# A third v buffer, a moved group norm product, a later normalisation and no split taps in softmax steps

## The chip, the cores and the metric

The kernel runs on one core of one Trainium2 chip. The metric is the device time of one launch in microseconds (us); less is better. All data are float32.

## What is computed

The input `x` has 4 images of 192 channels and 64x64 pixels. The result is `x` plus an attention branch on the group-normalised `x`:

```python
x = x + conv_ref(gn(x), ...)                  # gn: 32 groups of 6 channels

# conv_ref, cut
x_norm = layernorm_c(x, ln1_w, ln1_b)         # over the 192 channels of a pixel
q = dwconv3x3(conv1x1(x_norm, wq), dwq)       # the same for k and v
q, k, v = (t.reshape(B, 8, 24, H * W) for t in (q, k, v))
q = q / max(norm(q, axis=-1), 1e-12)          # k likewise
attn = softmax(einsum('bndl,bnel->bnde', q, k) * scale, axis=-1)
out = einsum('bnde,bnel->bndl', attn, v).reshape(B, C, H, W)
return layernorm_c(out, ln2_w, ln2_b)
```

## The kernel before

**Chunks and steps.** Each image is cut into 4 chunks of 16 rows (1024 pixels), so there are 16 chunks (`CH`), numbered through. The 192 channels lie as 64 partitions times 3 groups, with the two halves of a chunk's pixels on the two halves of the 128 partitions. A software pipeline runs over steps `d` from -3 to 17. In step `d` the depthwise products of chunk `d` (`d0 d1 d2`), their transposes (`T0` to `T2`) and the Gram product (`gram`) are made, the 1x1 convs of chunk `d+2` (`c0` to `c2` for q and k, `c3` for the first 128 channels of v, `c4` for the other 64 channels of v for two chunks at once, in odd steps), the layer norm sums of chunks `d+2` (`var`) and `d+3` (`mean`), and the output of chunk `d-4`. Outputs are made for two chunks at a time (`o0` to `o2`), in even steps. Steps 4, 8, 12 and 16 are softmax steps: an image's Gram matrix is then complete, and norms, softmax and turned attention (`n`, `rk`, `at`) are made.

**Orders written by hand.** The strings `EVEN`, `ODD`, `SOFT` and `ORDERS` list the tokens of a step; `tokens` turns them into (what, number, chunk). TensorE issues them in this order, and ScalarE follows it, evacuating each product. Three PSUM slots are used in turn for the tokens of `RING`; one bank, `stat`, for those of `STAT`. A token waits until the bank or slot before it has been read. `vo` and `mo` are `var` and `mean` with an output's sum of squares in the same go (`two_sums`). `gm` and `gv` are the two small products of an image's group norm; the steps with `gn_at(d)` (1, 5, 9) prepare image `(d + 3) // 4`.

**VectorE** has its own order, in the loop at the end of its block. It does the depthwise taps of v, which TensorE does for q and k only: `full_tap` for 128 channels of chunk `d` (nine taps, `n` 0 to 8, tile `vt` from `Yv[0]`), and `split_tap` for the other 64 channels of two chunks (nine taps, tile `vs` from `Yv[1]`), spread over the steps by `split_taps`. `tap_pair(d, n)` issues a full tap and the split tap that goes with it. The first tap of a row of nine is a `tensor_scalar` (L892), the others are `scalar_tensor_tensor` (L895), each waiting for the one before it in its row. Further: `sum_squares` (L865, L867), `normalise` (L887: multiply `z` by ScalarE's `rstd`, L572), `center` (L882: subtract the mean), `statistics` (L831), the group norm's stages 0 to 5 (L838 to L857), `scale_output` (L942, needs ScalarE's output factor, L593), `add_residual` (L950). In an even step that is not a softmax step the order is: sum of squares, statistics, tap pair 0, tap pair 1, `normalise(d+2)`, tap pairs 2 to 8, `center(d+3)`, `scale_output(d-4)`, `sum_squares(d+3)`, `add_residual(d-4)`.

**ScalarE** normalises by group (`affine`, L558), squares (`square(d+3)`, L564, issued just ahead of the evacuation of `c3`; it waits for `center(d+3)`), evacuates (`evacuate_v` into `Yv[0]`, L648 to L654; `evacuate_split`, L661 to L668; outputs L698 and their squares L704), and makes the factors (L570, L572 for `rstd`; L590, L593 for the output).

**GpSimd** adds the three groups of `z` (`sum_g`, L503, L505) and the outputs' squares in even steps (`sum_out`, L493, L496). **SyncE** issues all loads, the stores and the copies of `Yq` into `P3` that the depthwise products read.

Of the kernel before, what the change touches and what calls it, by code (L numbers as in the profile page):

```python
# [16 lines left out]
R = 16  # L17
# [48 lines left out]
SOFT = "n d0 rk var d1 at T0 d2 o0 T1 o1 c0 T2 o2 c1 c2 mo gram c3"  # L66
# [12 lines left out]
def tokens(d):  # L79
# [6 lines left out]
    for word in ORDERS.get(d, SOFT if soft_at(d) else ODD if d % 2 else EVEN).split():  # L86
# [4 lines left out]
                 "gm": (d + 3) // 4, "gv": (d + 3) // 4, "n": d // 4 - 1, "rk": d // 4 - 1, "at": d // 4 - 1}[what]  # L91
# [5 lines left out]
        if in_range(c) and (what not in ("gm", "gv") or gn_at(d)):  # L97
            found.append((what, n, c))
# [24 lines left out]
def split_taps(d):  # L123

    m, last = d // 2, d // 2 % 2
    if d % 2 == 0:
        return [(m - 1, n) for n in range(6, 9) if m > 0 and last] + [(m, n) for n in range(3 if last else 2)]
    return [(m, n) for n in (range(3, 9) if last else range(2, 6))]


def build(nc, x, wq, wk, wv, dwq, dwk, dwv, scale, ln1_w, ln1_b, ln2_w, ln2_b, out):
    ctx = ExitStack()
    with ctx:
# [38 lines left out]
        Yv = [sb("Yv0", [128, 2, R + 2, PW]), sb("Yv1", [128, 2, R + 2, PW])]  # L172
# [347 lines left out]
        def _(act):  # L520
# [83 lines left out]
            def evacuate(tok):  # L604
# [5 lines left out]
                if t == NQ:  # L610
                    if c >= 2:
                        act.wait_ge(vt_done, c - 1)
                    if c % 4 > 0:
                        act.wait_ge(evac_done, conv_n(c - 1, t))
                    evacuate_v(c, b, ps, bcol)
# [28 lines left out]
            def evacuate_v(c, b, ps, bcol):  # L644
                y, inner = Yv[0], slice(1, 1 + W)
                rows = ps[:, :].rearrange("p (r w) -> p r w", w=W)
                if c % 4 == 0:
                    nc.scalar.activation(y[:, b, 0, inner], zrow[:, 0:W], ACT.Copy)  # L648
                else:
                    nc.scalar.activation(y[:, b, 0, inner], y[:, 1 - b, R, inner], ACT.Copy)  # L650
                    nc.scalar.activation(y[:, 1 - b, R + 1, inner], rows[:, 0, :], ACT.Identity, bias=bcol)
# [139 lines left out]
        def _(dve):  # L791
# [106 lines left out]
            def full_tap(d, n):  # L898
# [8 lines left out]
                tap(Yv[0][:, d % 2, dh:dh + R, dw:dw + W], vt_of(d).rearrange("p (r w) -> p r w", w=W),  # L907
# [16 lines left out]
            def tap_pair(d, n):  # L924

                full_tap(d, n)
                at = n - 7 if soft_at(d) else n
                if 0 <= at < len(split_taps(d)):
                    split_tap(*split_taps(d)[at])
# [139 lines left out]
            for d in range(CH):  # L1069
# [16 lines left out]
                else:  # L1086
                    if ln and not (d % 2 == 1 and d > 4):
                        sum_squares(d + 2)
                    if gn:
                        for stage in range(1, 4):  # L1090
                            group_norm((d + 3) // 4, stage)
# [3 lines left out]
                if gn_at(d + 1):  # L1095
                    group_norm((d + 4) // 4, 0)
                if not soft:
                    tap_pair(d, 1)
                    if ln:
                        normalise(d + 2)  # L1100
                for n in range(1, ROUNDS + 1):
                    if gn and n in (1, 2):
                        group_norm((d + 3) // 4, 3 + n)
                    if d == CH - 1 and n in (5, 6, 7):
                        softmax(B - 1, n - 5)
                    if n > 1 or soft:
# [3 lines left out]
                if d % 2 == 0 and 0 <= d - 4 < CH - 6:  # L1110
                    scale_output(d - 4)
                    if in_range(d + 3):
                        sum_squares(d + 3)
                    add_residual(d - 4)
# [315 lines left out]
```

## Time and profile before

| | |
|---|---|
| median of 3 runs | 620.65 us (616.66, 620.65, 621.69) |
| profiled execution | 620.58 us, span 618.7 us |
| busy: TensorE, VectorE, ScalarE, GpSimd | 547.2, 487.5, 434.8, 81.7 us |
| VectorE: full taps into `vt` (L895), 120 instructions | 168.2 us, 1402 ns each |
| VectorE: split taps into `vs` (L895), 56 instructions | 83.9 us, 1498 ns each |
| mean granted clock of TensorE | 0.942 of full speed |

The span runs from the first to the last instruction. Busy time is the sum of an engine's instructions; idle time in front of an instruction is put down to the last thing that it waited for. In the rows below PE is TensorE, DVE is VectorE, ACT is ScalarE and POOL is GpSimd.

### The profile page before, as it was taken

Reading aid. Unit: us, or ns where it says so; the run is one execution under the profiler, and the core shown is the slowest. Engines: PE = TensorE matmul, PEld = TensorE weight load, DVE = VectorE, ACT = ScalarE, POOL = GpSimd, SP = SyncE. Lnnn points to the kernel's source line nnn. Section 1 sums busy time; section 2 is a strip of 40 time slices with the busy share of each in tenths; the row PEclk is TensorE's granted clock in tenths of the full one; section 3 lists DMA queues with packets and bytes.
Section 4 is the critical chain, followed back from the end, with each engine's and each line's share of the span. In section 5 each row is a group of like instructions: output and inputs, shape, how many; then the busy total and the mean of one; then the engine's idle time right before and its main releaser. Section 6 shows DMA issues by size and latency. Waiting matters only on the chain.

```text
span 618.7 us, 14179 instructions
## 1 busy us (share of the span) xinstructions
PE 547.2 (88%) x5668; PEld 279.0 (45%) x5668; DVE 487.5 (79%) x542; ACT 434.8 (70%) x956; POOL 81.7 (13%) x94
## 2 busy tenths in 40 slices
PE   2889898998989989999888989999969999897991
PEld 1643355554544445255444355255535365564220
DVE  2694398998977879869987879769977479798656
ACT  1436596897864979688845989688944997884561
POOL 3000020210200502050200503050200500000000
PEclk9669899999998989999988999999997999999895
DMA  9528499789946789679988177666767157874256
GB/s 196 92 64 211 108 204 201 156 169 208 199 113 144 144 197 212 167 171 208 214 168 216 45 185 198 144 180 164 201 153 194 45 139 201 231 192 106 52 153 153
DMA packets 86440, 100.53 MB, mean 162 GB/s; under 512 B 13604, under 2 KB 63336, under 8 KB 86376
## 3 DMA queue, kind: packets, MB, share of 16 engines
q1 hardware_dynamic: 85680, 99.19, 69.0%
q8 instruction: 45, 0.74, 0.5%
q10 hardware_dynamic: 696, 0.45, 0.4%
q14 instruction: 19, 0.16, 0.1%
HBM read 35.11 MB, written 12.58 MB: 77 GB/s over the span
## 4 chain that ended last, share of the span: by engine, by line
DVE 42%; PE 24%; issue 16%; ACT 12%; POOL 2%; DMA 2%; SPq 1%; DVEq 0%; ACTq 0%; POOLq 0%
DVE vt L895 15%; DVE vs L895 9%; PE slot L1245 7%; PE slot L1309 3%; PE slot L1261 3%; DVE z L882 3%; PE stat L1198 3%; DVE xr L950 2%; DVE z L887 2%; DVE ow L942 2%; DMA z<-in_x_dram 2%; PE slot L1313 2%; DVE z L895 2%; DVE xs L895 1%; PE slot L1277 1%
## 5 line engine op out<-in xcount | busy, mean ns | idle before, releaser
L1245 PE MATMUL slot<-z,wT 64*128 64x512 f32 x768 | 180.3, 609 | 5.7 <-DVE z L887 5.3
L895 DVE SCALAR_TENSOR_TENSOR vt<-Yv,dw_v,vt 128x1024 f32<-128x1024 f32 x120 | 168.2, 1402 | 1.9
L1245 PEld LDWEIGHTS slot<-z,wT 64*128 64x128 f32 x768 | 71.7, 189 | 90.5 <-issue 81.9
L1261 PE MATMUL slot<-P,wdw 64*32 64x256 f32 x3072 | 101.1, 401 | 1.2 <-issue 1.1
L895 DVE SCALAR_TENSOR_TENSOR vs<-Yv,dw_v,vs 128x1024 f32<-128x1024 f32 x56 | 83.9, 1498 | 5.5 <-ACT Yv L668 5.5
L1261 PEld LDWEIGHTS slot<-P,wdw 64*32 64x32 f32 x3072 | 57.8, 112 | 46.0 <-issue 31.7
L679 ACT ACTIVATE acc<-acc 128x256 f32<-128x256 f32 x168 | 67.9, 425 | 0.0
L724 ACT ACTIVATE acc<-slot 128x1024 f32<-128x1024 f32 x48 | 48.9, 1018 | 17.7 <-PE slot L1261 17.6
L639 ACT ACTIVATE Yq<-slot,bias 128x512 f32<-128x512 f32 x96 | 60.7, 691 | 0.0
L503 POOL TENSOR_TENSOR gsum<-z 128x512 f32<-128x512 f32 x13 | 21.0, 1616 | 283.3 <-ACT z L558 283.3
L564 ACT ACTIVATE sq<-z 128x1536 f32<-128x1536 f32 x16 | 23.7, 1481 | 45.8 <-DVE z L882 45.8
L1277 PE MATMUL slot<-ident,acc 128*128 128x128 f32 x384 | 52.9, 281 | 2.9 <-ACT acc L724 2.8
L1277 PEld LDWEIGHTS slot<-ident,acc 128*128 128x128 f32 x384 | 41.8, 142 | 26.5 <-issue 20.0
L732 ACT ACTIVATE qkT<-slot 128x1024 f32<-128x1024 f32 x48 | 49.0, 1021 | 5.2 <-PE slot L1277 5.1
L1289 PEld LDWEIGHTS gs<-qkT 128*96 128x96 f32 x512 | 45.4, 165 | 10.6 <-issue 9.3
L1289 PE MATMUL gs<-qkT 128*96 128x96 f32 x512 | 46.7, 249 | 1.1 <-ACT qkT L732 1.1
L887 DVE TENSOR_TENSOR z<-z,rstd 128x1536 f32<-128x1536 f32 x16 | 28.5, 1778 | 20.3 <-ACT rstd L572 20.3
L1309 PE MATMUL slot<-vt,attn_t 128*64 128x512 f32 x168 | 41.1, 610 | 2.1 <-ACT Yv L654 2.0
L679 ACT ACTIVATION_READ_ACCUMULATOR acc<-acc 128x1 f32 x168 | 35.2, 209 | 0.0
L882 DVE TENSOR_TENSOR z<-z,stat 128x1536 f32<-128x1536 f32 x16 | 28.0, 1749 | 7.9 <-PE stat L1209 4.5
L831 DVE BATCH_NORM_STATS2 bn<-xs 128x6 f32<-128x512 f32 x36 | 22.4, 678 | 6.5 <-DMA xs<-in_x_dram 6.5
L505 POOL TENSOR_TENSOR gsum<-gsum,z 128x512 f32<-128x512 f32 x13 | 26.4, 2029 | 1.0
(198 smaller groups left out, 658.9 us busy)
## 6 DMA issues: line engine op xcount, KB each, us to landing
P<-Yq SPq DMA_DIRECT2D x384, 132.0 KB, 3.4
z<-in_x_dram SPq DMA_DIRECT2D x30, 384.0 KB, 5.8
xr<-in_x_dram SPq DMA_DIRECT2D x26, 384.0 KB, 7.0
xs<-in_x_dram SPq DMA_DIRECT2D x24, 384.0 KB, 5.8
out_dram<-xr SPq DMA_DIRECT2D x24, 384.0 KB, 5.7
qkT<-in_x_dram SPq DMA_DIRECT2D x4, 384.0 KB, 6.5
out_dram<-qkT SPq DMA_DIRECT2D x4, 384.0 KB, 4.2
xr<-in_x_dram SPq DMA_DIRECT2D x6, 128.0 KB, 11.1
```

What stands on the lines that cost most here:

```text
L639: last = nc.scalar.activation(planes(t, b, x * (2 * PLANE + QP), [[PLANE + 1, 2], [QP, K2], [1, 32]]), ps[:, :].rearrange("p (a x c y) -> ...
L679: last = nc.scalar.activation(spare, acc[t][:, p], ACT.Square, accum_out=nsq[:, 4 * t + 2 * (p % 2) + p // 2, c % 4:c % 4 + 1])
L724: nc.scalar.activation(acc[t][:, :, :].rearrange("p a b -> p (a b)"), slot_of(tok)[:, :], ACT.Copy).then_inc(devac_done, 1)
L732: nc.scalar.activation(qkT[:, :, :, 128 * t:128 * t + 128].rearrange("p k q x -> p (k q) x"), slot_of(tok)[:, :].rearrange("p (r x) -> p r ...
L882: nc.vector.tensor_tensor(zb[:, :, :], zb[:, :, :], spread(stat[:, :]), ALU.subtract).then_inc(t_done, 1)
L887: nc.vector.tensor_tensor(zb[:, :, :], zb[:, :, :], spread(rstd[:, :]), ALU.mult).then_inc(z_done, 1)
L895: nc.vector.scalar_tensor_tensor(out=o, in0=src, scalar=wcol, in1=o, op0=ALU.mult, op1=ALU.add).then_inc(done if n == ROUNDS else step, 1)
L1245: last = nc.tensor.matmul(dst[:, HN * j:HN * j + HN], wT[half(j), g, 128 * t:128 * t + 128], zb[half(j), g, :], start=(g == 0), stop=(g == ...
L1261: last = nc.tensor.matmul(dst[32 * k:32 * k + 32, at:at + PX], wdw[half(h), NG * t + g, dd, :], P3[half(h), t, g, :].rearrange("p (a e) -> ...
L1277: last = nc.tensor.transpose(at, acc[t][:, 2 * h + r, 128 * k:128 * k + 128], ident[:, :])
L1289: last = nc.tensor.matmul(gs[0:P, P * h:P * h + P], q, kk, start=(d % 4 == 0 and k == 0 and pos == 0 and h == 0), stop=(d % 4 == 3 and k = ...
L1309: nc.tensor.matmul(dst[half(j), HN * i:HN * i + HN], attn_t[:, b, cols], v_tile[:, HN * j:HN * j + HN], start=True, stop=False, tile_posit ...
```

## The change

Four edits.

1. `Yv[0]` gets a third buffer. The evacuation of v for chunk `c` waits for the taps of chunk `c - 3` instead of `c - 2`, and buffers go by `c % 3`.
2. The token `gm` of images 2 and 3 moves from the head of `ODD` to the tail of `SOFT`; VectorE's stages 1 to 3 of that group norm move from the beginning of steps 5 and 9 to the end of steps 4 and 8, ahead of `add_residual`. Image 1 keeps its place (step 1).
3. `split_taps` is empty for softmax steps. The two split taps that steps 4, 8 and 12 did beside full taps 7 and 8 are done in steps 5, 9 and 13, which now do split taps 0 to 5 beside full taps 0 to 5 (before: 2 to 5 beside 0 to 3).
4. In even steps with an output that are not softmax steps (6 and 10; step 14 has no `normalise`), `normalise(d+2)` is issued behind tap pair 3 instead of tap pair 1.

```diff
--- before.py
+++ after.py
@@ -63,7 +63,7 @@
 
 EVEN = "o0 o1 o2 d0 var d1 T0 d2 T1 c0 T2 c1 c2 mo gram c3"
 ODD = "gm d0 vo d1 gv T0 d2 T1 c0 T2 c1 c2 mean gram c3 c4"
-SOFT = "n d0 rk var d1 at T0 d2 o0 T1 o1 c0 T2 o2 c1 c2 mo gram c3"
+SOFT = "n d0 rk var d1 at T0 d2 o0 T1 o1 c0 T2 o2 c1 c2 mo gram c3 gm"
 ORDERS = {
     -3: "mean",
     -2: "var@0 mean@1 c0 c1 c2 var@1 c3",
@@ -88,13 +88,15 @@
         what, n = (name[0], int(name[1])) if name[-1].isdigit() else (name, 0)
         usual = {"o": d - 4, "ovar": d - 4, "d": d, "T": d, "gram": d, "c": d + 2, "var": d + 2, "mean": d + 3,
                  "vo": d + 2, "mo": d + 3,
-                 "gm": (d + 3) // 4, "gv": (d + 3) // 4, "n": d // 4 - 1, "rk": d // 4 - 1, "at": d // 4 - 1}[what]
+                 "gm": (d + 4) // 4, "gv": (d + 3) // 4, "n": d // 4 - 1, "rk": d // 4 - 1, "at": d // 4 - 1}[what]
         c = int(at) if at else usual
         if name == "c4" and c % 2 == 0:
             continue
         if what in ("vo", "mo") and not in_range(d - 4):
             what = {"vo": "var", "mo": "mean"}[what]
-        if in_range(c) and (what not in ("gm", "gv") or gn_at(d)):
+        if what == "gm" and not (d == 1 or soft_at(d) and gn_at(d + 1)) or what == "gv" and not gn_at(d):
+            continue
+        if in_range(c):
             found.append((what, n, c))
     return found
 
@@ -123,9 +125,11 @@
 def split_taps(d):
 
     m, last = d // 2, d // 2 % 2
+    if soft_at(d):
+        return []
     if d % 2 == 0:
-        return [(m - 1, n) for n in range(6, 9) if m > 0 and last] + [(m, n) for n in range(3 if last else 2)]
-    return [(m, n) for n in (range(3, 9) if last else range(2, 6))]
+        return [(m - 1, n) for n in range(6, 9) if m > 0] + [(m, n) for n in range(3 if last else 2)]
+    return [(m, n) for n in (range(3, 9) if last else range(2 if d == 1 else 0, 6))]
 
 
 def build(nc, x, wq, wk, wv, dwq, dwk, dwv, scale, ln1_w, ln1_b, ln2_w, ln2_b, out):
@@ -169,7 +173,7 @@
 
         Yq = sb("Yq", [128, NQ, 2, 4 * PLANE])
         P3 = sb("P3", [128, NQ, NG, RUN])
-        Yv = [sb("Yv0", [128, 2, R + 2, PW]), sb("Yv1", [128, 2, R + 2, PW])]
+        Yv = [sb("Yv0", [128, 3, R + 2, PW]), sb("Yv1", [128, 2, R + 2, PW])]
         acc = [sb(f"acc{t}", [128, 4, PX]) for t in range(NQ)]
         vt = sb("vt", [128, 5, N])
         vs = sb("vs", [128, 2, N])
@@ -608,11 +612,11 @@
                 ps = slot_of(tok)
                 bcol = bias[:, t:t + 1]
                 if t == NQ:
-                    if c >= 2:
-                        act.wait_ge(vt_done, c - 1)
+                    if c >= 3:
+                        act.wait_ge(vt_done, c - 2)
                     if c % 4 > 0:
                         act.wait_ge(evac_done, conv_n(c - 1, t))
-                    evacuate_v(c, b, ps, bcol)
+                    evacuate_v(c, ps, bcol)
                     return
                 if t == SPLIT:
                     if c > 3:
@@ -641,14 +645,14 @@
                                                 ACT.Identity, bias=bcol)
                 last.then_inc(evac_done, 1)
 
-            def evacuate_v(c, b, ps, bcol):
-                y, inner = Yv[0], slice(1, 1 + W)
+            def evacuate_v(c, ps, bcol):
+                y, b, prior, inner = Yv[0], c % 3, (c - 1) % 3, slice(1, 1 + W)
                 rows = ps[:, :].rearrange("p (r w) -> p r w", w=W)
                 if c % 4 == 0:
                     nc.scalar.activation(y[:, b, 0, inner], zrow[:, 0:W], ACT.Copy)
                 else:
-                    nc.scalar.activation(y[:, b, 0, inner], y[:, 1 - b, R, inner], ACT.Copy)
-                    nc.scalar.activation(y[:, 1 - b, R + 1, inner], rows[:, 0, :], ACT.Identity, bias=bcol)
+                    nc.scalar.activation(y[:, b, 0, inner], y[:, prior, R, inner], ACT.Copy)
+                    nc.scalar.activation(y[:, prior, R + 1, inner], rows[:, 0, :], ACT.Identity, bias=bcol)
                 if c % 4 == 3:
                     nc.scalar.activation(y[:, b, R + 1, inner], zrow[:, 0:W], ACT.Copy)
                 nc.scalar.activation(y[:, b, 1:1 + R, inner], rows, ACT.Identity, bias=bcol).then_inc(evac_done, 1)
@@ -904,7 +908,7 @@
                         dve.wait_ge(o_mm, 3 * ((d - 5) // 2) + 3)
                 t = OUTER[n - 1] if n else CENTER
                 dh, dw = TAPS[t]
-                tap(Yv[0][:, d % 2, dh:dh + R, dw:dw + W], vt_of(d).rearrange("p (r w) -> p r w", w=W),
+                tap(Yv[0][:, d % 3, dh:dh + R, dw:dw + W], vt_of(d).rearrange("p (r w) -> p r w", w=W),
                     dw_v[:, 0, t:t + 1], n, 8 * d, tap_step[0], vt_done)
 
             def split_tap(m, n):
@@ -924,9 +928,8 @@
             def tap_pair(d, n):
 
                 full_tap(d, n)
-                at = n - 7 if soft_at(d) else n
-                if 0 <= at < len(split_taps(d)):
-                    split_tap(*split_taps(d)[at])
+                if n < len(split_taps(d)):
+                    split_tap(*split_taps(d)[n])
 
             def copied(q):
 
@@ -1086,23 +1089,26 @@
                 else:
                     if ln and not (d % 2 == 1 and d > 4):
                         sum_squares(d + 2)
-                    if gn:
+                    if d == 1:
                         for stage in range(1, 4):
-                            group_norm((d + 3) // 4, stage)
+                            group_norm(1, stage)
                     if stats_of(d):
                         statistics(stats_of(d))
                     tap_pair(d, 0)
                 if gn_at(d + 1):
                     group_norm((d + 4) // 4, 0)
+                late = d % 2 == 0 and not soft and 0 <= d - 4 and ln
                 if not soft:
                     tap_pair(d, 1)
-                    if ln:
+                    if ln and not late:
                         normalise(d + 2)
                 for n in range(1, ROUNDS + 1):
                     if gn and n in (1, 2):
                         group_norm((d + 3) // 4, 3 + n)
                     if d == CH - 1 and n in (5, 6, 7):
                         softmax(B - 1, n - 5)
+                    if late and n == 4:
+                        normalise(d + 2)
                     if n > 1 or soft:
                         tap_pair(d, n)
                 if d % 2 == 0 and in_range(d + 3):
@@ -1111,6 +1117,9 @@
                     scale_output(d - 4)
                     if in_range(d + 3):
                         sum_squares(d + 3)
+                    if gn_at(d + 1):
+                        for stage in range(1, 4):
+                            group_norm((d + 4) // 4, stage)
                     add_residual(d - 4)
                 elif 0 <= d - 4 < CH - 6:
                     finish(d - 4)
```

## Rows read from the trace of the kernel before

**Rows 1.** The page, chain that ended last: share of the span by engine.
```profile
DVE 42%; PE 24%; issue 16%; ACT 12%; POOL 2%; DMA 2%; SPq 1%; DVEq 0%; ACTq 0%; POOLq 0%
```

**Rows 2.** Waits, whole span: engine, line, releaser: us in total, times, longest.
```profile
DVE z L887 <- ACT rstd L572: 20.3, 8, 5.9
...
DVE ow L942 <- ACT gsum L593: 8.8, 3, 3.1
DVE vs L892 <- PE slot L1313: 8.6, 3, 5.6
```

**Rows 3.** Timeline, DVE, end of step 4: start, us, instruction, [idle before].
```profile
215.65 1.75 DVE L882 TENSOR_TENSOR z<-z,stat 128x1536 f32<-128x1536 f32 x1 [0.53 <-PE stat L1209]
220.46 1.76 DVE L942 TENSOR_TENSOR ow<-ow,gsum 128x1536 f32<-128x1536 f32 x1 [3.05 <-ACT gsum L593]
```

**Rows 4.** Timeline, DVE, step 5.
```profile
225.45 0.15 DVE L842 TENSOR_REDUCE gm<-stat 128x1 f32<-128x3 f32 x1
...
226.10 0.16 DVE L851 TENSOR_TENSOR gm<-mv,gm 128x3 f32<-128x3 f32 x1
...
235.97 1.28 DVE L895 SCALAR_TENSOR_TENSOR vs<-Yv,dw_v,vs 128x1024 f32<-128x1024 f32 x1
237.17 2.30 DVE L895 SCALAR_TENSOR_TENSOR vt<-Yv,dw_v,vt 128x1024 f32<-128x1024 f32 x1
...
241.60 6.56 DVE L895 SCALAR_TENSOR_TENSOR vt<-Yv,dw_v,vt 128x1024 f32<-128x1024 f32 x5
...
251.93 1.75 DVE L882 TENSOR_TENSOR z<-z,stat 128x1536 f32<-128x1536 f32 x1
```

**Rows 5.** Timeline, DVE, steps 6 and 7.
```profile
268.91 1.94 DVE L887 TENSOR_TENSOR z<-z,rstd 128x1536 f32<-128x1536 f32 x1 [5.86 <-ACT rstd L572]
...
274.36 0.74 DVE L892 TENSOR_SCALAR vs<-Yv,dw_v 128x1024 f32<-128x1024 f32 x1
...
287.34 1.75 DVE L942 TENSOR_TENSOR ow<-ow,gsum 128x1536 f32<-128x1536 f32 x1
...
311.63 3.91 DVE L895 SCALAR_TENSOR_TENSOR vt<-Yv,dw_v,vt 128x1024 f32<-128x1024 f32 x3
```

**Rows 6.** Timeline, POOL, steps 4 to 6.
```profile
206.73 3.35 POOL L493 TENSOR_TENSOR osq<-osq 128x1024 f32<-128x1024 f32 x1
...
237.06 1.33 POOL L503 TENSOR_TENSOR gsum<-z 128x512 f32<-128x512 f32 x1 [2.39 <-ACT z L558]
...
263.25 2.36 POOL L493 TENSOR_TENSOR osq<-osq 128x1024 f32<-128x1024 f32 x1 [22.65 <-ACT osq L704]
266.87 2.37 POOL L496 TENSOR_TENSOR osq<-osq 128x1024 f32<-128x1024 f32 x1 [1.26 <-ACT osq L704]
```

**Rows 7.** Timeline, ACT, step 6.
```profile
253.71 1.48 ACT L564 ACTIVATE sq<-z 128x1536 f32<-128x1536 f32 x1 [5.79 <-DVE z L882]
...
265.70 1.02 ACT L704 ACTIVATE osq<-slot 128x1024 f32<-128x1024 f32 x1 [1.52 <-POOL osq L493]
...
274.52 0.26 ACT L627 ACTIVATE Yq<-zrow 128x66 f32<-128x66 f32 x1 [0.20 <-PE slot L1245]
...
285.65 0.63 ACT L593 ACTIVATE gsum<-gsum 128x512 f32<-128x512 f32 x1
```

**Rows 8.** Timeline, PE, steps 5, 6 and 13.
```profile
225.70 1.12 PE L1209 MATMUL stat<-sq,mean_bd 64*64 64x512 f32 x2 [2.22 <-issue]
...
271.63 2.85 PE L1245 MATMUL slot<-z,wT 64*128 64x512 f32 x12
...
511.56 2.85 PE L1245 MATMUL slot<-z,wT 64*128 64x512 f32 x12 [0.90 <-DVE z L887]
```

**Rows 9.** Windows: PE, PEld, DVE, ACT, POOL busy; clock; DMA share; GB/s.
```profile
225.40:227.70 2.30, 2.00 (x16) 0.42 (x24) 2.20 (x8) 0.00 (x0) 0.00 (x0) 0.53 0.83 178
```

**Rows 10.** Timeline, DVE, head of step 14.
```profile
528.13 0.75 DVE L892 TENSOR_SCALAR vt<-Yv,dw_v 128x1024 f32<-128x1024 f32 x1 [1.51 <-ACT Yv L654]
531.89 1.28 DVE L895 SCALAR_TENSOR_TENSOR vs<-Yv,dw_v,vs 128x1024 f32<-128x1024 f32 x1 [3.01 <-ACT Yv L668]
```

## The prediction, made before the changed kernel was run

> **What bounds the kernel now.** I read the chain of work that ended last first: VectorE holds 42% of it, more than TensorE and ScalarE together [rows 1], so VectorE's order decides most steps. Then the list of waits: where VectorE stands still, it waits for ScalarE's layer norm factor before `normalise` (L887), for ScalarE's output factor before `scale_output` (L942), and, before the first split tap (L892, tile `vs`), for TensorE's output product [rows 2]. These three are what the change is aimed at. The timeline then tells which kind of step is bound by what; the reader should compare start times, not busy shares.
>
> *Softmax step 4* (steps 8 and 12 repeat it). VectorE's `center` waits 0.53 us for a TensorE product and `scale_output` then 3.05 us for ScalarE's factor (L593) [rows 3]; over the three softmax steps the second wait is 8.8 us [rows 2]. VectorE is idle near the end of these steps; taking work from it there gains nothing.
>
> *Odd step 5.* From the end of step 4 to `center` at 251.93 VectorE runs on, from instruction to instruction [rows 4], and ScalarE waits 5.79 us for that `center` before it can square [rows 7]. VectorE sets this step; whatever is added to it is paid.
>
> *Even step 6.* ScalarE starts with that square at 253.71 and works on with hardly a wait (1.52 us for GpSimd at 265.70, 0.20 us for TensorE at 274.52) until the output factor is done at 285.65 + 0.63 = 286.28 [rows 7]. VectorE waits 5.86 us at `normalise` (268.91) and starts `scale_output` at 287.34, only 1.06 us after that factor is ready [rows 5, 7]. So of what VectorE saves in step 6 at most 1.06 us reaches the end. Step 10 repeats step 6; the waits there are alike.
>
> **Part 1, third v buffer.** ScalarE's copy of v for chunk d+2 no longer waits for the taps of chunk d, but of chunk d-1. In ScalarE's order `square(d+3)` stands directly ahead of that copy, and it waits for `center(d+3)`, which VectorE issues behind all taps of step d. The wait taken away is always met already. Only step 13 has no such square, and there the copy's conv starts at 511.56 and is TensorE's own pace [rows 8]. Cost and gain 0. A few more columns in two set-up memsets of GpSimd lie ahead of a start that waits for input. If the square were moved, this cover would go, but it is not.
>
> **Part 2, group norm product.** The token `gm` goes from the head of an odd step's list to the tail of the list before it: TensorE's order is the same. Only VectorE's three stages (four instructions, from 225.45 to 226.26, 0.8 us) move ahead of `add_residual`, some 2 us earlier [rows 4]. Their sum on VectorE does not change; the residual, and so the store on SyncE's queue and the copies queued behind it, come 0.8 us later; those copies feed the next step's products. TensorE's two-sum product waits 2.22 us for the first of those instructions (it frees the statistics bank) [rows 8]; it starts some 2 us sooner. What is late next is `normalise(7)`, behind two tap pairs of VectorE, so the convs start at most 0.5 us sooner and nothing reaches `center`. Value 0; bounds 0 and -0.5 a step.
>
> **Part 3, split taps.** Two taps of each of pairs 2, 4 and 6 go from softmax steps 4, 8, 12 to odd steps 5, 9, 13. In the softmax step the gain is 0 (the two waits above grow instead); at most 8.6 us if VectorE set these ends [rows 2]. In the odd step: today five full taps stand alone after the last pair, 6.56 us; then two of them alternate with split taps, 4 x 1.20 (pitch, 235.97 to 237.17) and three stand alone, 3.91 us as in step 7: 8.71, so +2.15 [rows 4, 5]. The first split tap is now the plain product (0.74) where an accumulating one (1.28) stood: -0.54 [rows 4, 5]. Sum +1.6 us in steps 5 and 9. In step 13 TensorE waits 0.90 us for `normalise` [rows 8], which comes 0.54 sooner, and VectorE has slack (1.51 and 3.01 us waiting for ScalarE at the head of step 14) that takes the 1.6 [rows 10]: -0.5 there.
>
> **Part 4, late normalisation in steps 6 and 10.** Two tap pairs, 3 x 1.20 + 0.66 = 4.3 us, now fill the 5.86 us in which VectorE waits. The question is GpSimd, which in just that gap adds squares: 2.36 us from 263.25 and 2.37 us from 266.87, while VectorE stands still [rows 6]. Where VectorE works beside it, the same 1024-wide addition takes 3.35 us (206.73) [rows 6]. And a tap issued at 237.17, with a GpSimd addition running from 237.06 to 238.39, takes 2.30 us [rows 4, 6]: it ends 1.2 us after the addition, as if it had begun only then. So these two engines take turns. Bounds for the price to the taps in the gap: 0 (no collision), about 1.0 each for two taps (as at 237.17), or the whole of both additions. I take the last, since the rows show turns and these additions are longer.
>
> On step 6's old clock: tap 263.0 to 264.2; first addition, asked for at 263.25, 264.2 to 266.5; two taps to 268.9; second addition (asked for about 267.8, ScalarE's square being 0.93 late) to 271.3; last tap to 271.95; `normalise` 271.95 to 273.65. ScalarE's factor, 0.93 later, is ready at 269.8, so VectorE, not ScalarE, is now last there. The conv that began at 271.63 [rows 8] begins at about 273.7, +2.07. ScalarE waited 0.20 us for it at 274.52 and runs on from there to the output factor [rows 7]: 286.28 becomes 288.35, and `scale_output` 287.34 becomes 288.4, +1.06. `center` moves forward and waits for its mean.
>
> The rule behind this is in the Trainium skill, "SBUF — State Buffer", section "Who interferes with whom": a VectorE instruction with two inputs in SBUF and a GpSimd instruction that reads SBUF share a port as an exclusive lock, and the second to issue blocks until the first is through. The trace agrees (3.35 against 2.36 us, 2.30 against 1.28) [rows 4, 6]. By that rule the sum is the one here; by 1.0 us for each of two taps the whole would be +2.5 us.
>
> **Sum.** Parts 3 and 4 add in steps 5 and 6, since ScalarE, GpSimd and VectorE of step 6 all start from `center` of step 5: 1.6 + 1.06 = 2.66, the same in steps 9 and 10: 5.3; step 13 -0.5. Together +4.8 us. Bounds of an even step with its odd one: without collision the factor is ready as before plus 1.6, less the slack of 1.06: +0.55; with it +2.66. The profiled execution took 620.58 us (span 618.7), the median is 620.65: 620.6 + 4.8 = 625.4.
>
> **Rivals.** *No collision, edits nearly cancel.* The taps slip between GpSimd's additions: 2 x 0.55 - 0.5 = +0.6, 621.2. For it: the first addition is asked for only 0.25 us after the gap begins, so a small shift reorders them. Against: a shift changes the order, not the sum of turns.
>
> *TensorE's clock falls.* In step 5 TensorE idled 2.22 us and then ran its product at a granted clock of 0.53, near the lower (1.2 GHz) of its two levels [rows 8, 9]. The change makes its stops in steps 6 and 10 longer (copy of v 1.6 us later; about 1 us ahead of the conv). If the conv at 271.63 runs at half clock, its 2.85 us [rows 8] double and lie on ScalarE's path: +2.85 in each of two steps, 631.1; in one, 628.2. Against: at present stops of about 1 us pass without it; it decides only if the stop ahead of the conv is what costs the clock.
>
> *Faster: VectorE sets the end of the even steps.* If the output factor (L593) is ready before VectorE is done with `center`, the 4.3 us filled in are all gained: 1.6 - 4.3 = -2.7, twice, and -0.5: 614.7. For it: VectorE holds most of the chain [rows 1]. Against: the factor is only 1.06 us ahead today, so it decides only if ScalarE's chain gets 3 us shorter, for which it has only waits of 1.7 us [rows 7].
>
> *The change does nothing* is covered by the first rival for parts 1 and 2.
>
> **How the numbers follow.** Forecast (+4.8) 0.52; no collision 0.20; clock 0.16; faster 0.12. The likeliest gives 625.4. The three runs lie from 4.0 below to 1.0 above the median. The range begins at 621.2 - 4.0 = 617 and ends at 628.2 + 1.0 = 629; left out are the faster case (0.12) and the clock in both steps (0.08). A difference under 1%, 6.2 us, is about what a measurement of this kernel cannot tell from none. Slower than 626.9: a quarter of the forecast and nearly all of the clock case, 0.28. Faster than 614.4: half of its case and a little for runs that lie low, 0.10. Within: 0.62.
>
> **What would show it.** Right: in steps 6 and 10 the first GpSimd addition takes about 3.3 us and a tap beside it 2 us or more; the wait at L887 there is near 0, `scale_output` waits instead for L593; odd steps 5 and 9 are 1.6 us longer from `scale_output` to `scale_output`; the softmax steps' waits for L593 do not shrink; the square (L564) in steps 5 and 9 waits longer. Wrong: softmax steps that get shorter (part 3), a copy of v that starts ahead of its square's `center` (part 1), or a `scale_output` of step 6 less than 1 us later than today counted from step 5's `center` (part 4). The forecast falls if ScalarE's chain in step 6 is shorter than 32 us.

## The result, and the profile after

| | before | after |
|---|---|---|
| median of 20 runs each | 619.86 us (616.05 to 622.09) | 624.0 us (622.25 to 627.9) |
| after / before | | 1.0074, 95% interval 1.0055 to 1.0092 |
| profiled execution | 620.58 us, span 618.7 | 622.72 us, span 620.9 |

By the ratio the change costs 4.6 us (3.4 to 5.7; the two medians lie 4.1 apart), where +4.8 was forecast. The kernel is slower by 0.7%, which is small, but the interval does not reach zero.

The page of the changed kernel, busy time first, then the chain by engine:

```profile
PE 545.3 (88%) x5668; PEld 279.1 (45%) x5668; DVE 494.7 (80%) x542; ACT 434.9 (70%) x956; POOL 83.9 (14%) x94
...
DVE 38%; PE 26%; issue 14%; ACT 13%; DMA 3%; SPq 2%; POOL 2%; ACTq 0%; DVEq 0%; POOLq 0%
```

VectorE's share of the chain fell from 42% to 38% [rows 1] and its busy time rose by 7 us: there are as many taps, but they take longer. The list of waits says where the waits went:

```profile
ACT sq L568 <- DVE z L886: 48.3, 9, 8.2
...
DVE z L886 <- PE stat L1218: 18.6, 3, 9.6
...
DVE ow L945 <- ACT gsum L597: 14.0, 5, 3.0
...
DVE z L891 <- ACT rstd L576: 7.5, 6, 2.6
```

Two of the three waits aimed at shrank or left the list: `normalise` for `rstd` from 20.3 to 7.5 us, the first split tap for TensorE from 8.6 us to nothing [rows 2]. They came back elsewhere: `center` now waits 18.6 us for TensorE's mean, where it waited 4.5, and `scale_output` 14.0 instead of 8.8 us for ScalarE's factor. (Lines of the new kernel: `center` L886, `normalise` L891, taps L896 and L899, `scale_output` L945, output factor L597, GpSimd's additions L497 and L500.)

VectorE's timeline shows each of these, step 4 (213 to 220), step 5 (226 to 252), step 6 (262 to 288) and the head of step 14:

```profile
213.33 1.76 DVE L886 TENSOR_TENSOR z<-z,stat 128x1536 f32<-128x1536 f32 x1 [4.49 <-PE stat L1218]
218.13 1.76 DVE L945 TENSOR_TENSOR ow<-ow,gsum 128x1536 f32<-128x1536 f32 x1 [3.04 <-ACT gsum L597]
...
226.31 0.74 DVE L896 TENSOR_SCALAR vs<-Yv,dw_v 128x1024 f32<-128x1024 f32 x1
...
243.51 3.91 DVE L899 SCALAR_TENSOR_TENSOR vt<-Yv,dw_v,vt 128x1024 f32<-128x1024 f32 x3
...
251.19 1.75 DVE L886 TENSOR_TENSOR z<-z,stat 128x1536 f32<-128x1536 f32 x1
...
262.22 1.28 DVE L899 SCALAR_TENSOR_TENSOR vt<-Yv,dw_v,vt 128x1024 f32<-128x1024 f32 x1
263.41 3.38 DVE L899 SCALAR_TENSOR_TENSOR vs<-Yv,dw_v,vs 128x1024 f32<-128x1024 f32 x1
266.72 1.27 DVE L899 SCALAR_TENSOR_TENSOR vt<-Yv,dw_v,vt 128x1024 f32<-128x1024 f32 x1
267.91 2.87 DVE L896 TENSOR_SCALAR vs<-Yv,dw_v 128x1024 f32<-128x1024 f32 x1
270.70 1.75 DVE L891 TENSOR_TENSOR z<-z,rstd 128x1536 f32<-128x1536 f32 x1
...
287.18 1.76 DVE L945 TENSOR_TENSOR ow<-ow,gsum 128x1536 f32<-128x1536 f32 x1 [2.41 <-ACT gsum L597]
...
534.15 1.28 DVE L899 SCALAR_TENSOR_TENSOR vs<-Yv,dw_v,vs 128x1024 f32<-128x1024 f32 x1 [2.48 <-ACT Yv L672]
```

In step 4 `center` waits 4.49 us where it waited 0.53, and then `scale_output` 3.04 us where it waited 3.05 [rows 3]: the removed split taps became waiting. In step 6 `normalise` waits for nothing, but two of the taps issued ahead of it are stretched. GpSimd in step 6 shows by what:

```profile
262.50 3.21 POOL L497 TENSOR_TENSOR osq<-osq 128x1024 f32<-128x1024 f32 x1 [24.78 <-ACT osq L708]
266.97 3.26 POOL L500 TENSOR_TENSOR osq<-osq 128x1024 f32<-128x1024 f32 x1 [1.26 <-ACT osq L708]
```

Each of its two additions has VectorE at work beside it and takes 3.2 us instead of 2.36 [rows 6]; the tap beside each takes 3.38 or 2.87 instead of 1.28 or 0.74. ScalarE and TensorE then carry the delay to the end of the step:

```profile
252.97 1.48 ACT L568 ACTIVATE sq<-z 128x1536 f32<-128x1536 f32 x1 [6.54 <-DVE z L886]
...
265.81 1.02 ACT L708 ACTIVATE osq<-slot 128x1024 f32<-128x1024 f32 x1 [2.38 <-POOL osq L497]
...
275.40 0.26 ACT L631 ACTIVATE Yq<-zrow 128x66 f32<-128x66 f32 x1 [0.98 <-PE slot L1254]
...
286.52 0.63 ACT L597 ACTIVATE gsum<-gsum 128x512 f32<-128x512 f32 x1
```

```profile
272.50 2.85 PE L1254 MATMUL slot<-z,wT 64*128 64x512 f32 x12 [0.70 <-DVE z L891]
```

Counted from step 5's `center`, the conv starts 21.31 us later (before 19.70, [rows 4, 8]), the factor is ready at 35.96 (before 34.35, [rows 4, 7]) and `scale_output` starts at 35.99 (before 35.41, [rows 4, 5]): 1.61 us of delay, of which 1.06 is swallowed because `scale_output` used to come that long after its factor.

**Where the time went**, from starts on VectorE in the two profiles (4 to 5 and 8 to 9 from `scale_output` to `scale_output`, 5 to 6 and 9 to 10 from `center` to `scale_output`, 12 to 14 from `scale_output` to the first split tap):

| us | step 4 to 5 | 8 to 9 | 5 to 6 | 9 to 10 | 12 to 14 |
|---|---|---|---|---|---|
| before | 27.62 | 25.85 | 35.41 | 35.41 | 31.38 |
| after | 29.21 | 27.44 | 35.99 | 36.01 | 30.85 |
| difference | +1.59 | +1.59 | +0.58 | +0.60 | -0.53 |

That makes +3.8. In these two profiles softmax steps 4, 8 and 12, from the `center` of the step ahead to their `scale_output`, differ by -1.74, +1.44 and -0.66; with these -1.0 and -0.6 from work ahead of step 3's `center` the sum is +2.3, and the profiled executions differ by +2.14. That is less than the 4.1 between the medians because the profiled execution of before lies 0.7 us above its median and that of the changed kernel 1.3 us below. Step 4's 1.74 goes with TensorE's clock, and no single edit decides it (last section).

### The profile page after: what moved, and what is told of

Same layout as the page of the kernel before. It is cut to its first block, busy times and chain, and to the rows that moved or that the text cites. A ratio compares the mean times of both kernels' runs of the same rounds, so it can differ in the third digit from the quotient of the medians.

```text
span 620.9 us, 14179 instructions
## 1 busy us (share of the span) xinstructions
PE 545.3 (88%) x5668; PEld 279.1 (45%) x5668; DVE 494.7 (80%) x542; ACT 434.9 (70%) x956; POOL 83.9 (14%) x94
## 4 chain that ended last, share of the span: by engine, by line
DVE 38%; PE 26%; issue 14%; ACT 13%; DMA 3%; SPq 2%; POOL 2%; ACTq 0%; DVEq 0%; POOLq 0%
DVE vt L899 12%; DVE vs L899 8%; PE slot L1254 5%; PE slot L1318 5%; PE slot L1270 4%; ACT acc L683 3%; DVE z L886 2%; DVE xr L953 2%; PE slot L1322 2%; PE stat L1207 2%; DVE ow L945 2%; DMA P<-Yq 2%; SPq L392 2%; ACT Yq L643 2%; DVE z L891 2%
## 5 line engine op out<-in xcount | busy, mean ns | idle before, releaser
L899 DVE SCALAR_TENSOR_TENSOR vt<-Yv,dw_v,vt 128x1024 f32<-128x1024 f32 x120 | 172.2, 1435 | 1.8
L1270 PE MATMUL slot<-P,wdw 64*32 64x256 f32 x3072 | 99.5, 393 | 1.2 <-issue 1.2
L899 DVE SCALAR_TENSOR_TENSOR vs<-Yv,dw_v,vs 128x1024 f32<-128x1024 f32 x56 | 84.8, 1515 | 4.9 <-ACT Yv L672 4.9
L886 DVE TENSOR_TENSOR z<-z,stat 128x1536 f32<-128x1536 f32 x16 | 28.0, 1749 | 22.0 <-PE stat L1218 18.6
L891 DVE TENSOR_TENSOR z<-z,rstd 128x1536 f32<-128x1536 f32 x16 | 28.0, 1752 | 7.5 <-ACT rstd L576 7.5
L562 ACT ACTIVATE z<-z,gn_b,gn_a 128x1536 f32<-128x1536 f32 (+1 forms) x15 | 24.4, 1635 | 4.4 <-DVE gn_b L861 4.4
```

Source lines behind the costliest of these rows:

```text
L886: nc.vector.tensor_tensor(zb[:, :, :], zb[:, :, :], spread(stat[:, :]), ALU.subtract).then_inc(t_done, 1)
L891: nc.vector.tensor_tensor(zb[:, :, :], zb[:, :, :], spread(rstd[:, :]), ALU.mult).then_inc(z_done, 1)
L899: nc.vector.scalar_tensor_tensor(out=o, in0=src, scalar=wcol, in1=o, op0=ALU.mult, op1=ALU.add).then_inc(done if n == ROUNDS else step, 1)
L1270: last = nc.tensor.matmul(dst[32 * k:32 * k + 32, at:at + PX], wdw[half(h), NG * t + g, dd, :], P3[half(h), t, g, :].rearrange("p (a e) -> ...
```

## The experiments

All times are ratios to the kernel before with their 95% intervals; the microseconds are that share of 620.

**Each edit alone, and my own center_first.** Edit 4 alone is the new place of `normalise`:

```diff
+                late = d % 2 == 0 and not soft and 0 <= d - 4 and ln
-                    if ln:
+                    if ln and not late:
                         normalise(d + 2)
...
+                    if late and n == 4:
+                        normalise(d + 2)
```

(In the diffs of this section `...` marks left-out lines.)

> The kernel before with the fourth edit alone: normalise behind tap pair 3 in steps 6 and 10. My theory: two taps now take turns with the two GpSimd additions, each addition takes about 3.2 us instead of 2.36, and from center of step 5 to scale_output of step 6 it is 36.0 us (before 35.4); odd step 5 keeps its 27.6 us from scale_output to scale_output. Time +1.2 us in all. Rival (VectorE sets the end of the even steps): 35.4 - 4.3 = 31.1 us, time -8 us.

1.0034 (1.0009 to 1.006), +2.1 us. Steps 5 to 6 and 9 to 10 took 35.98 and 36.01, the odd steps 27.66 and 25.72: the +0.58 belongs to edit 4 alone.

Edit 3 alone is the new `split_taps`, whose list each step takes from tap 0:

```diff
+    if soft_at(d):
+        return []
...
-        return [(m - 1, n) for n in range(6, 9) if m > 0 and last] + ...
+        return [(m - 1, n) for n in range(6, 9) if m > 0] + ...
-    return [(m, n) for n in (range(3, 9) if last else range(2, 6))]
+    return [(m, n) for n in (range(3, 9) if last else range(2 if d == 1 else 0, 6))]
```

> The kernel before with the third edit alone: no split taps in softmax steps. My theory: step 5 from scale_output to scale_output 29.2 us (before 27.6), step 9 likewise, from scale_output of step 12 to the first accumulating split tap of step 14 30.9 us (before 31.4); softmax steps no shorter but for TensorE's clock, their waits for the output factor stay about 3 us; step 6 keeps 35.4 us. Time +2.7 us. Rival (the softmax steps are set by VectorE): softmax steps up to 2.9 us shorter each, time -4 us or more.

1.0076 (1.0049 to 1.0104), +4.7 us, more than expected. The steps agree with the reasons (29.22, 27.44, and 30.85 at the end: +1.60, +1.59, -0.53) and step 10 adds 0.20: 2.85. Its profiled execution, 623.26 us, lies 2.68 above that of before (620.58), which agrees with the steps. The rest of the 4.7 is in none of the steps of its profile that edit 3 touches; what it is stays open.

Edits 1 and 2 alone, their two main lines:

```diff
-SOFT = "n d0 rk var d1 at T0 d2 o0 T1 o1 c0 T2 o2 c1 c2 mo gram c3"
+SOFT = "n d0 rk var d1 at T0 d2 o0 T1 o1 c0 T2 o2 c1 c2 mo gram c3 gm"
...
-        Yv = [sb("Yv0", [128, 2, R + 2, PW]), sb("Yv1", [128, 2, R + 2, PW])]
+        Yv = [sb("Yv0", [128, 3, R + 2, PW]), sb("Yv1", [128, 2, R + 2, PW])]
```

> The kernel before with the first two edits alone: third v buffer and moved group norm product. My theory: no step changes (27.6, 35.4 and 31.4 us as in the kernel before), only TensorE's product in step 5 starts about 2 us sooner behind VectorE's group norm stage; time within 0.5 us. Rival (the v buffer lets ScalarE run ahead): ScalarE's square in step 5 waits less than 5.8 us or its copy of v starts ahead of it, and steps get shorter.

1.0015 (0.9987 to 1.0044): nothing that can be told from zero, with odd steps of 27.60 and 25.82 and even ones of 35.65 and 35.40. Yet edit 2 did not take TensorE's stop away, it moved it. The stop of 2.22 us ahead of the two-sum product of step 5 is down to 0.23, and 3.17 us of waiting for `normalise` stand ahead of the conv instead; the conv then runs at a granted clock of 0.50, the lower level. First the conv of the kernel before, then of this one:

```profile
234.29 2.85 PE L1245 MATMUL slot<-z,wT 64*128 64x512 f32 x12
```

```profile
232.83 5.49 PE L1253 MATMUL slot<-z,wT 64*128 64x512 f32 x12 [3.17 <-DVE z L889]
```

Counted from step 4's `scale_output` it begins 0.27 us sooner and ends 2.37 later. VectorE sets step 5, so the step is no longer for it.

The fourth kernel tests the claim that VectorE sets the odd steps and ScalarE waits for its `center`: on the kernel before, `center(d+3)` goes ahead of `finish(d-4)` (scaling and residual) in odd steps.

```diff
-                elif 0 <= d - 4 < CH - 6:
-                    finish(d - 4)
-                if d % 2 == 1 and in_range(d + 3):
-                    center(d + 3)
+                else:
+                    if d % 2 == 1 and in_range(d + 3):
+                        center(d + 3)
+                    if 0 <= d - 4 < CH - 6:
+                        finish(d - 4)
```

> The kernel before with one edit of my own: in odd steps center(d+3) is issued ahead of scale_output and add_residual of chunk d-4. If it is ScalarE's chain from center of the odd step that sets the even steps, as my theory has it, ScalarE's square starts about 3.8 us sooner in steps 5, 7, 9 and 11, and steps 5 to 6 and 9 to 10 together get about 3.9 us shorter each, the head of the softmax steps 2 to 3 us each: -10 to -14 us in all. Rival (VectorE's total work sets the pace): no more than the 1.5 us wait for the square in each of four steps, -6 us.

0.9859 (0.98 to 0.9917), -8.7 us. The interval (-12.4 to -5.1) reaches both the expectation and its rival's -6, so the time alone does not decide; the steps do. ScalarE's square in step 5 now waits 1.90 us (5.79 before, [rows 7]):

```profile
248.05 1.49 ACT L564 ACTIVATE sq<-z 128x1536 f32<-128x1536 f32 x1 [1.90 <-DVE z L882]
```

From `scale_output` of step 4 to that of step 6 it took 64.60 us (before 66.88), from step 11 to 12 42.14 (before 47.44), but from step 7 to 8 46.11 (before 46.15). Steps 4 to 6 gained 2.28 us, more than the rival's 1.5 and less than the 3.9 expected: `center` of step 5 came 3.80 sooner after `scale_output` of step 4, but from it to `scale_output` of step 6 it took 36.93 instead of 35.41, and ScalarE there has three new waits for TensorE's output products, 1.99 us in all. In steps 7 to 8 the gain was lost behind GpSimd. Its, VectorE's and TensorE's timelines in step 7 of this kernel:

```profile
298.23 9.62 POOL L503 TENSOR_TENSOR gsum<-z 128x512 f32<-128x512 f32 x1 [22.73 <-ACT z L558]
307.92 2.13 POOL L505 TENSOR_TENSOR gsum<-gsum,z 128x512 f32<-128x512 f32 x1
```

```profile
304.25 1.27 DVE L895 SCALAR_TENSOR_TENSOR vs<-Yv,dw_v,vs 128x1024 f32<-128x1024 f32 x1
305.45 5.68 DVE L895 SCALAR_TENSOR_TENSOR vt<-Yv,dw_v,vt 128x1024 f32<-128x1024 f32 x3
312.21 1.75 DVE L882 TENSOR_TENSOR z<-z,stat 128x1536 f32<-128x1536 f32 x1 [1.08 <-PE stat L1199]
```

```profile
310.10 2.07 PE L1199 MATMUL stat<-gsum,mean_bd 128*128 128x512 f32 x2 [4.87 <-POOL gsum L505]
```

GpSimd's first addition of `z` is listed with 9.62 us (starved, in the words used below), while six alternating taps (starting 298.27 to 304.25) keep their undisturbed 1.27 us each; it ends in the first taps that stand alone (305.45). TensorE stood 4.87 us for it and `center` another 1.08; TensorE's mean product then took 2.07 us and the Gram product behind it 4.87, where center_bubble below, with no such stop, has 1.13 and 2.88.

**Is it GpSimd's addition that costs edit 4 its gain?** On the kernel before, and on the kernel before with edit 4, GpSimd's two additions of steps 6 and 10 are cut to 8 of 1024 columns, so the variance of those outputs lacks the rest.

```diff
+                cut = slice(0, 8) if q in (2, 6) else slice(0, N)
-                nc.gpsimd.tensor_tensor(first, first, square_of(q, 1), ALU.add)...
+                nc.gpsimd.tensor_tensor(first[:, cut], first[:, cut], square_of(q, 1)[:, cut], ALU.add)...
...                                                     (the second addition likewise)
```

> The kernel before with most of GpSimd's two additions of squares left out in steps 6 and 10 (8 of 1024 columns are added; the output's variance there lacks the rest). My theory: ScalarE no longer waits 1.52 us for GpSimd, VectorE's normalise in step 6 comes 1.5 us sooner, and from center of step 5 to scale_output of step 6 it is 33.9 us instead of 35.4, now set by VectorE.

> The same with the late normalisation (the fourth edit alone on the kernel before; the same parts of the additions are left out). My theory (the taps' turns with GpSimd's additions are what the late normalisation costs): taps in the gap take 1.28 us each, and the stretch from center of step 5 to scale_output of step 6 is 32.9 us, 1.0 us shorter than without the late normalisation, where with the full additions it is 0.6 us longer. Rival (the later convs of TensorE cost it, whatever GpSimd does): it stays 0.5 us or more longer than 33.9.

From step 5's `center` to step 6's `scale_output` the first took 34.11 us and the second 34.12; in step 10 34.91 and 34.92. With the additions out of the gap edit 4 costs nothing, so the collision with them is the cause of the +0.58. But that VectorE would then set step 6, and that the free gap would gain about a microsecond, were misses: edit 4 gains nothing at all. VectorE's timeline of the second kernel in step 6 says why:

```profile
267.11 1.76 DVE L888 TENSOR_TENSOR z<-z,rstd 128x1536 f32<-128x1536 f32 x1 [0.31 <-ACT rstd L573]
...
281.16 1.75 DVE L883 TENSOR_TENSOR z<-z,stat 128x1536 f32<-128x1536 f32 x1 [1.88 <-PE stat L1213]
285.57 1.76 DVE L943 TENSOR_TENSOR ow<-ow,gsum 128x1536 f32<-128x1536 f32 x1 [2.65 <-ACT gsum L594]
```

The taps fit into the gap undisturbed, `normalise` waits 0.31 us, and what VectorE gains it waits for behind: 1.88 us for TensorE's mean and 2.65 us for ScalarE's factor. In both kernels TensorE stops for 1.4 us behind the first output products and then runs without a stop to that mean, so TensorE, not VectorE, is last there. One run of each came out at 621.65 and 619.64 us.

**center_first on the changed kernel** (the edit shown above, on the kernel after):

> The changed kernel with center ahead of scale_output and add_residual in odd steps. My theory: the odd steps still pay 1.6 us for the split taps, and the late normalisation is now worth more or less than before according to whether VectorE or ScalarE sets step 6; slower than the same edit on the kernel before by about 2.7 us (split taps) plus 0 to 2 us. Rival (the four edits only lacked this one): as fast as it or faster.

0.9865 (0.9813 to 0.9917), not to be told from center_first, where it was expected to be slower by the change's cost. The odd steps still pay (30.87 and 29.10 against 29.33 and 27.50), but this profile has no starved addition, and steps 7 to 8 took 41.29 us instead of 46.11. The expectation took the change's cost as the only difference. Beside center_bubble (below), whose profile has no starved addition either, that cost is there again: steps 4 to 6 take 67.06 against 64.56, 8 to 10 63.50 against 62.86, and the medians are 609.89 against 607.12.

**The whole change without edit 3, and without edit 4** (the diffs above, reversed):

> The changed kernel with the third edit taken back: the softmax steps do their two split taps again. My theory: steps 5 and 9 from scale_output to scale_output 27.6 and 25.8 us as in the kernel before, the stretch to scale_output of step 6 still 36.0 us (the late normalisation's turns), step 13 back to 31.4; time 1.2 us above the kernel before, some 2.6 us below the changed one. Rival (what costs is the third buffer or the moved product): time stays 4 us above the kernel before.

> The changed kernel with the fourth edit taken back: normalise behind tap pair 1 in every plain step. My theory: 29.2 us in odd step 5, 35.4 us to scale_output of step 6; time 2.7 us above the kernel before. If the time is 3.5 us or more above it while these stretches hold, something outside of them costs too, for instance a GpSimd addition that waits through a row of alternating taps, of which steps 5 and 9 now have twelve on end.

Without edit 3: 1.003 (1.0005 to 1.0055), +1.9 us, odd steps back at 27.60 and 25.84, even ones at 36.02 and 36.00. Without edit 4: 1.0073 (1.0044 to 1.0102), +4.5 us, as much as the whole change. Step 6 is back at 35.41, but step 10 took 37.00. TensorE at the head of step 10, first in the kernel after, then in the one without edit 4:

```profile
399.08 3.25 PE L1318 MATMUL slot<-vt,attn_t 128*64 128x512 f32 x8 [3.55 <-ACT Yv L658]
402.26 1.09 PE L1322 MATMUL slot<-vs,attn_s 64*64 64x512 f32 x8
403.28 1.94 PE L1318 MATMUL slot<-vt,attn_t 128*64 128x512 f32 x8
```

```profile
401.49 3.68 PE L1318 MATMUL slot<-vt,attn_t 128*64 128x512 f32 x8 [3.55 <-ACT Yv L658]
405.10 1.99 PE L1322 MATMUL slot<-vs,attn_s 64*64 64x512 f32 x8
407.01 2.15 PE L1318 MATMUL slot<-vt,attn_t 128*64 128x512 f32 x8
```

Behind the same stop of 3.55 us (0.90 in the kernel before) one group of products is slowed in the one kernel, and two and the start of a third in the other, in windows whose granted clock was 0.78 and 0.56 to 0.58, towards the lower of its two levels (1.2 of 2.4 GHz). The clock rival thus exists, at the head of step 10 and not at the conv whose doubling I priced. It costs nothing in the kernel after (step 10 took 36.01, step 6 35.99) and 1.59 us without edit 4. It is seen only with edit 3, whose longer odd step makes the stop: in split_alone 2.49 us and a first group of 3.41, in the profiles without edit 3 stops of at most 1.42 at this place and 1.94. But such a stop does not always bring it: at the head of step 6 of the kernel without edit 4 the products behind 3.56 us took 1.94.

**Keeping the addition from starving.** In steps 3, 7 and 11 the order `f3 s3 f4 s4` of full and split taps becomes `f3 f4 s3 s4`, so that a tap waits twice for the one before it; alone, and together with center_first.

```diff
-                    if n > 1 or soft:
+                    if d in (3, 7, 11) and n in (3, 4):
+                        if n == 3:
+                            full_tap(d, 3)
+                            full_tap(d, 4)
+                            split_tap(*split_taps(d)[3])
+                            split_tap(*split_taps(d)[4])
+                    elif n > 1 or soft:
                         tap_pair(d, n)
```

> The kernel before with another order of four taps in steps 3, 7 and 11: full taps 3 and 4 next to each other, then split taps 3 and 4, so that each second one waits for the one before it. Theory (GpSimd's addition gets its turn only where VectorE leaves a gap, or by luck of the phase): no GpSimd addition of z takes more than 2.4 us, the profile's odd cases of 7 to 10 us are gone, runs scatter less and the median is 0 to 2 us lower. Rival (those cases have another cause): they still turn up, in one of two profiles with this edit at least.

> The kernel before with center ahead of scale_output and add_residual in odd steps, and with the other order of four taps in steps 3, 7 and 11. Theory: without it one profile of two showed a GpSimd addition of 9.6 us in step 7, the centre behind it 1 us late and the softmax step's head 3 us slower, and single times of 607 and 612; with it none over 2.4 us, times about 607, 12 us under the kernel before. Rival: as without it, 607 to 612.

Alone: 1.0005 (0.9981 to 1.0029), no gain, and the runs scatter as before (616.42 to 621.88), where less was expected. The kernel before has no starved addition in its profile, so there was perhaps nothing to gain. With center_first: 0.9797 (0.977 to 0.9823), median 607.12 us, the lowest of all: 12.6 us less than before and some 17 less than the changed kernel. From center_first's -8.7 it can't be told apart for certain, as the intervals overlap. GpSimd and VectorE in step 7 of it:

```profile
298.48 2.38 POOL L503 TENSOR_TENSOR gsum<-z 128x512 f32<-128x512 f32 x1 [23.99 <-ACT z L558]
```

```profile
298.45 3.49 DVE L895 SCALAR_TENSOR_TENSOR vt<-Yv,dw_v,vt 128x1024 f32<-128x1024 f32 x2
301.86 3.61 DVE L895 SCALAR_TENSOR_TENSOR vs<-Yv,dw_v,vs 128x1024 f32<-128x1024 f32 x2
```

The addition that asked at the same place takes 2.38 us, and steps 7 to 8 took 41.30 us. That the two dependent pairs let it in is suggested, not shown: it is one profile against one, center_first_after has no starved addition without them, and two of center_first's four runs reach 607 us too (606.95 and 607.47).

## Why the prediction was right or wrong

**What bounds the kernel** held: the softmax steps' waits for the output factor are unchanged (3.04 where 3.05 was), the odd steps grew by just what was added, and the even steps by less than the delay of ScalarE's chain. center_first shows it from the other side.

**Part 1 and 2** cost nothing that can be told from zero, as forecast. TensorE's two-sum product now waits 0.23 us instead of 2.22 [rows 8]:

```profile
221.39 0.65 PE L1218 MATMUL stat<-sq,mean_bd 64*64 64x512 f32 x2 [0.23 <-DVE sq L871]
```

The conv behind it begins hardly sooner, as part 2 had it. What part 2 left out is that the stop comes back ahead of that conv, with the clock at its lower level (5.49 instead of 2.85 us in buffer_and_gm).

**Part 3**: +1.6 in steps 5 and 9 came as +1.59, -0.5 in step 13 as -0.53, 0 in the softmax steps as a longer wait of `center`. By the prediction's own sign, softmax steps that get shorter, steps 4 and 12 speak against it (-1.74, -0.66) and step 8 does not (+1.44); late_alone, which keeps the split taps, has a step 12 of 42.00 (before 43.59), so such differences come without edit 3 too. What it left out is the longer stop of TensorE at the head of step 10.

**Part 4**: the turns came as forecast, two additions of 3.2 us instead of 3.3, a tap beside each. The term that was mis-sized is the even step: +1.06 forecast, +0.58 and +0.60 measured, which is the prediction's own sign of part 4 being wrong (less than 1 us later). The step that failed is the old clock's "last tap to 271.95" and with it "+2.07" for the conv. Counted from `center`, `normalise` starts at 19.51 us where the forecast put it at 20.02, and the conv is 1.61 late. The hand-over is quicker than I had it: the tap that ends at 266.72 needs 1.20 us and so began at 265.52, 0.2 ahead of the end of the addition as listed (265.71); the plain tap that ends at 270.70 needs 0.66 and began 0.2 ahead of 270.23. Twice 0.2 is most of the 0.5. The rows had it already: the prediction has the tap of 237.17 end 1.2 us after GpSimd's addition, but it ends at 239.47, 1.08 after 238.39, and the next one begins at 239.39 [rows 4, 6].

**The sum** of these steps is +3.8, not +4.8; the time moved by 4.6 (3.4 to 5.7). That the forecast came so close is partly luck: the mis-sized term made it 1.0 too large, and in the softmax steps single profiles differ by more than that. Edit 4 alone cost 2.1 us, but on top of the other three nothing that can be told from zero (1.0074 against 1.0073), and edit 3's +4.7 is more than its steps show. Measured alone the three parts sum to +7.7 (2.1, 4.7 and 0.9, each uncertain by about 1.7) against 4.6 together; that they do not add up is likely, not shown. How much of the rest is TensorE's clock and how much GpSimd is open.

**Rivals.** "No collision" fell: both additions collided. "TensorE's clock falls" fell at the conv of steps 6 and 10 (2.85 us in both), and held at the head of step 10, as told. In step 5, off the path, the conv did run near half clock (0.62 granted) behind a stop of 2.63 us; this comes with edit 2 (5.49 us in buffer_and_gm and undo_split, 2.85 in split_alone, which lacks it):

```profile
231.16 4.49 PE L1254 MATMUL slot<-z,wT 64*128 64x512 f32 x12 [2.63 <-DVE z L891]
```

"VectorE sets the end of the even steps" fell twice: in the change, and with the collision taken away, where the even step was the same with and without edit 4.

## What to carry to other kernels

A gap of an engine is worth filling only if that engine is the last one at the end of the stage: VectorE's idle 5.86 us here lay in a step that ScalarE's and TensorE's chain set. And work should not go into a stage without slack: the taps that edit 3 took out of the softmax steps, where VectorE waits at the end anyway, went into odd steps that VectorE sets. Before filling a gap, look at who works in it: an engine that takes turns with yours has been using just that gap. And where another engine waits for one instruction in a step that yours sets (here the square for `center`), its place in the order can be worth more than levelling the load: here the same instructions in another order gave 1.4% (center_first) and 2% (center_bubble).

## What the runs showed of the hardware that was not expected

**Turns are not fair.** A GpSimd addition of `z` that takes 1.26 us at its shortest and up to 2.4 elsewhere was listed with 7.26 to 9.62 us in seven kernels (center_first 9.62, buffer_and_gm 7.26, short_adds 9.56, short_adds_late 9.52 and 9.24, split_alone 9.40, undo_split 7.61, undo_late 9.23), always in a row of alternating taps. None appears in the profiles of before, after, late_alone, center_first_after and the two kernels with the dependent pairs. The Trainium skill, "SBUF — State Buffer", section "Who interferes with whom", has the engine that issues first keep the shared port for its whole instruction while the other fully blocks. Single pairs agree (3.38 beside 3.21 us above), but the one that waits is not always served next: in center_first GpSimd stood through six taps that each took their undisturbed 1.27 us. Why it is not served is not shown.

**The granted clock after a stop is not the same each time.** Softmax step 4 begins with TensorE's stop of 2.31 us for VectorE. Windows of 4 us behind it, first of the kernel before, then of the kernel after (busy time of PE, PEld, DVE, ACT, POOL; granted clock; DMA share; GB/s):

```profile
184.90:188.90 4.00, 4.00 (x32) 1.94 (x38) 2.17 (x9) 1.05 (x5) 0.00 (x0) 0.50 1.06 217
188.90:192.90 4.00, 4.00 (x61) 2.00 (x46) 2.21 (x4) 2.03 (x3) 0.00 (x0) 0.68 0.99 185
```

```profile
184.31:188.31 4.00, 3.35 (x72) 1.77 (x70) 2.61 (x11) 1.54 (x6) 0.00 (x0) 1.00 1.06 215
188.31:192.31 4.00, 4.00 (x82) 2.97 (x83) 3.41 (x7) 2.42 (x3) 0.00 (x0) 1.00 0.98 184
```

The stop and the work are the same, but the 64 depthwise products behind it took 3.66 us in the one and 1.96 in the other. Counted from step 3's `center`, TensorE is through with them and what stands around them 2.46 us later (14.44 against 11.98); waits take up 0.7 of that, and 1.74 are left at the end of step 4. Of the eight kernels with edits of the change or the dependent pairs alone or none, the four with 3.57 or 3.66 us there (before, late_alone, undo_late, bubble) had a step 4 of 43.5 us, and the four with 1.96 (after, split_alone, buffer_and_gm, undo_split) one of 41.8 to 42.1. Edits 1 and 2, 3 and 4 stand on both sides, so no one of them decides it; each kernel has one profile. short_adds, the same as before in step 4, fits too (3.60 and 43.55), but short_adds_late had 3.24 us and only 41.97: there TensorE was through after 12.88 us, and the waits took up nearly all of the 0.90 to 11.98. In steps 8 and 12 no such rule was found.
